# One attention and state-space layer on one core: GpSimd's small steps, ScalarE's function tables, a second place for value weights, and the order of the Toeplitz load

### What is the reference?

```python
h = einsum("bct,bcd->bdt", x, W[condition])            # 32 x 32 tokens, 512 features
q, k, v = h @ Wq + bq, h @ Wk + bk, h @ Wv + bv        # 32 heads of 128
q, k = rms_norm(q, gq), rms_norm(k, gk)                # norm over all 4096 columns
p = softmax(einsum("bhqd,bhkd->bhqk", q, k) / sqrt(128))
x = x + einsum("bhqk,bhkd->bqhd", p, v).reshape(B, S, 4096) @ Wo + bo
# state-space convolution, 64 complex states for each of 32 channels, length 512
dt = exp(log_dt); A = -exp(log_A_real) + 1j * A_imag; dtA = A * dt[:, None]
Ct = C * (exp(dtA) - 1) / A
K = 2 * einsum("hn,hnl->hl", Ct, exp(dtA[:, :, None] * arange(512))).real
y = (causal_conv(x, K) + x * D[:, None]) * (arange(512) < length[:, None])
out = x + y @ kernel + bias + lora(y) + lora_shared(y) # LoRA matrices summed by gate
```

### What was edited?

GpSimd's fourth token sum goes to DVE. The exponential of the state-space part is cut in two, and `combine` for heads 5 to 8 is placed between the pieces; the addition of `bo` to `acc` is cut from two pieces into eight. ScalarE runs Sqrt and Exp once on a small tile `probe` ahead of their use, takes the first scores' Exp two value groups sooner, and runs `tables` behind quad 2 instead of inside it. `wv_raw1` takes the value weights of quad 1, which are loaded and split during quad 0's values. `toep0` is loaded ahead of the LoRA writes. The bodies of `exp_reduce` and `exp_series` are the two halves of the old `exp_in_place`, which still calls both.

```diff
         ((_, x_nat),
          (wo_raw, _, wv_raw),
+         (_, wv_raw1),
          (_, ang, expo, mult, quarter, quarter_pi),
          (_, la_nat, lb_nat),
          (_, a_turn, b_turn),
@@ -155,6 +157,7 @@
          (wo_lo, wo_hi, _, wv_lo, wv_hi, v_sb, p_blocks, attn_hi, attn_lo)) = overlay(
             [gap(76), ("x_nat", [P, G, FEAT], F32)],
             [("wo_raw", [P, QUAD, FEAT], F32), gap(24), ("wv_raw", [P, KC, 512], F32)],
 ...
+            [gap(8), ("wv_raw1", [P, KC, 512], F32)],
 ...
-            def load_v(t):
-                sp.dma_start(wv_raw[:], wv_cols[:, :, bass.ds(t * 512, 512)]).then_inc(wv_in, 16)
+            def load_v(t, tile=wv_raw, done=wv_in):
+                sp.dma_start(tile[:], wv_cols[:, :, bass.ds(t * 512, 512)]).then_inc(done, 16)
 
             def load_o(t, tile):
                 sp.dma_start(tile[:], wo_rows[:, bass.ds(t * QUAD, QUAD), :]).then_inc(wo_in, 16)
@@ -313,9 +317,8 @@
             sp.wait_ge(wlo_ok, HEADS - 1)
             load_v(0)
             sp.wait_ge(p4_mm, HEADS)
+            load_v(1, wv_raw1, wv1_in)
             load_o(0, wo_raw)
-            sp.wait_ge(v_mm, G)
-            load_v(1)
             load_pair(1)
 ...
             sp.wait_ge(turned, 2)
+            sp.wait_ge(soft, 6 * (NQ - 1) + 1)
+            sp.dma_start(toep0[:], bass.AP(kpad.tensor, 0, [[1, P], [PADL, 16], [1, 512]])).then_inc(toep_in0, 16)
 ...
+            gp.memset(probe[:], 1.0).then_inc(probe_ok, 1)
 ...
-            token_sums(3)
 ...
+            def exp_reduce(x, k, poly):
 ...
+            def exp_series(x, k, poly):
 ...
+            combine(5, 1, 96)
             step(gp.memset(sm("t2"), -1.0))
             step(gp.tensor_tensor(sm("rden"), sm("den"), sm("t2"), ALU.pow))
+            combine(6, 0, 128)
             step(gp.tensor_copy(sm("ex"), sm("xr")))
-            combine(5, 1, 96)
-            exp_in_place(sm("ex"), sm("t0"), sm("t1"))
-            combine(6, 0, 128)
+            exp_reduce(sm("ex"), sm("t0"), sm("t1"))
+            combine(7, 1, 128)
+            exp_series(sm("ex"), sm("t0"), sm("t1"))
+            combine(8, 0, 160)
             pool.wait_ge(bo_in, 16)
             pool.wait_ge(acc_in, 16)
-            for n in range(2):
-                gp.tensor_tensor(acc[:, 4 * n:4 * n + 4, :], acc[:, 4 * n:4 * n + 4, :], repeat(bo_rows[:], 1, 4),
-                                 ALU.add).then_inc(acc_set, 1)
-                combine(7 + n, 1 - n, 128 + 32 * n)
-            combine(9, 1, 160)
-            with pool.Fori(5, HEADS // 2) as i:
+            for g in range(G):
+                gp.tensor_tensor(acc[:, g, :], acc[:, g, :], bo_rows[:], ALU.add).then_inc(acc_set, 1)
+                combine(9 + g, (g + 1) % 2, 32 * ((9 + g) // 2) + 32)
+            combine(17, 1, 288)
+            with pool.Fori(9, HEADS // 2) as i:
                 for j in range(2):
                     combine(i * 2 + j, j, i * 32 + 32)
 ...
-                act.wait_ge(t_ok, 13 + n)
+                act.wait_ge(t_ok, 9 + n)
+                act.wait_ge(t3_ok, n + 1)
 ...
+            extract(HEADS - 2)
             square_k(HEADS - 1, 1)
-            extract(HEADS - 2)
 ...
-                act.wait_ge(wv_in, t * 16 + 16)
+                act.wait_ge(wv_in, t * 16)
                 act.wait_ge(v_mm, t * G)
                 sc.activation(wv_hi[:].rearrange("p c n -> p (c n)"), wv_raw[:].rearrange("p c n -> p (c n)"),
                               ACT.Copy).then_inc(wvhi_ok, 1)
 
             value_out(0, 0)
             extract(HEADS - 1)
-            value_out(0, 1)
+            act.wait_ge(probe_ok, 1)
+            sc.activation(probe[:], probe[:], ACT.Sqrt).then_inc(probe_done, 1)
             act.wait_ge(norm, 1)
             sc.activation(var_k[:], inv_norm[:], ACT.Sqrt).then_inc(std_ok, 1)
-            for g in range(2, 6):
+            act.wait_ge(probe_done, 1)
+            sc.activation(probe[:], probe[:], ACT.Exp).then_inc(probe_done, 1)
+            for g in range(1, 4):
                 value_out(0, g)
             exp_scores(0)
-            for g in range(6, G):
+            for g in range(4, G):
                 value_out(0, g)
-
-            def quad(t, tables=False, first=False):
-                attn_out(t, range(4))
-                if first:
-                    split_v(1)
-                attn_out(t, range(4, 8))
+            act.wait_ge(wv1_in, 16)
+            act.wait_ge(v_mm, G)
+            sc.activation(wv_hi[:].rearrange("p c n -> p (c n)"), wv_raw1[:].rearrange("p c n -> p (c n)"),
+                          ACT.Copy).then_inc(wvhi_ok, 1)
+
+            def tables():
+
+                act.wait_ge(ang_ok, 1)
+                sc.activation(sm("thx"), sm("xr"), ACT.Tanh, scale=0.5).then_inc(fn_ok, 1)
+                sc.activation(ang[:], ang[:], ACT.Sin).then_inc(fn_ok, 1)
+                sc.activation(expo[:], expo[:], ACT.Exp).then_inc(fn_ok, 1)
+
+            def quad(t):
+                attn_out(t)
+                if isinstance(t, int) and t == 0:
+                    act.wait_ge(wvlo_ok, 2)
                 split_o(t)
                 for g in range(5):
                     value_out(t + 1, g)
-                if tables:
-                    act.wait_ge(ang_ok, 1)
-                    sc.activation(sm("thx"), sm("xr"), ACT.Tanh, scale=0.5).then_inc(fn_ok, 1)
-                    sc.activation(ang[:], ang[:], ACT.Sin).then_inc(fn_ok, 1)
-                    sc.activation(expo[:], expo[:], ACT.Exp).then_inc(fn_ok, 1)
                 exp_scores(t + 1)
                 for g in range(5, G):
                     value_out(t + 1, g)
 
-            quad(0, first=True)
+            quad(0)
             split_v(2)
             quad(1)
             split_v(3)
-            quad(2, tables=True)
+            quad(2)
+            tables()
 ...
-            for n, (chunks, tok) in enumerate(((CH1, 0), (CH1, 1), (CH2, 1), (CH2, 0))):
+            b11, b12, b21, b22 = (mix_f[:, chunks, HALF * n + 3 * P:HALF * n + HALF] for chunks in (CH1, CH2) for n in range(2))
+            dve.wait_ge(mixf_ok, 4)
+            dve.wait_ge(mixhi_ok, G)
+            v.tensor_tensor(b11, b12, b11, ALU.subtract).then_inc(t3_ok, 1)
+            dve.wait_ge(t3_ok, 1)
+            v.tensor_tensor(b12, b22, b12, ALU.subtract).then_inc(t3_ok, 1)
+            v.tensor_tensor(b22, b22, b11, ALU.subtract).then_inc(t3_ok, 1)
+            dve.wait_ge(t3_ok, 3)
+            v.tensor_tensor(b21, b21, b22, ALU.subtract).then_inc(t3_ok, 1)
+
+            def t_low(n):
+
+                chunks, tok = ((CH1, 0), (CH1, 1), (CH2, 1), (CH2, 0))[n]
                 dve.wait_ge(thi_ok, n + 1)
                 v.tensor_tensor(t_lo[:, chunks, halves(tok)], mix_f[:, chunks, halves(tok)],
 ...
+            for n in range(3):
+                t_low(n)
+            dve.wait_ge(gqk_ok, 1)
+            post("c11", 0, 0)
+            t_low(3)
+            post("u2", 0, 0)
+            split_lo(1, 1)
+            for part in ("u4", "c12", "c22", "u3"):
+                post(part, 0, 0)
 ...
+            split_v(1, raw=wv_raw1)
 
             def attn_out(t, units=range(8)):
 
@@ -1391,7 +1428,7 @@
                     accumulate(t, (3 + c,), first)
                 accumulate(t, (7,), first)
 
-            dve.wait_ge(acc_set, 2)
+            dve.wait_ge(acc_set, G)
```

More of the change, by code:

```diff
@@ L104, in build_program @@
         d_rows = sb("d_rows", [CA, 32])
+        probe = sb("probe", [P, 1])
         gate_b = sb("gate_b", [P, G, NLORA])
@@ L193, in build_program @@
         mix_mm, mixhi_ok, mixlo_ok, mixf_ok = (sem(n) for n in ("mix_mm", "mixhi_ok", "mixlo_ok", "mixf_ok"))
-        t_ok, thi_ok, tlo_ok = sem("t_ok"), sem("thi_ok"), sem("tlo_ok")
+        t_ok, t3_ok, thi_ok, tlo_ok = sem("t_ok"), sem("t3_ok"), sem("thi_ok"), sem("tlo_ok")
         gqk_ok = sem("gqk_ok")
@@ L205, in build_program @@
         kern_mm, kern_ok, kern_d, kpad_out = sem("kern_mm"), sem("kern_ok"), sem("kern_d"), sem("kpad_out")
-        kzero_ok, d_zero = sem("kzero_ok"), sem("d_zero")
+        kzero_ok, d_zero, probe_ok = sem("kzero_ok"), sem("d_zero"), sem("probe_ok")
+        probe_done = sem("probe_done")
         vk_mm, vq_mm, var_ok, std_ok, norm = (sem(n) for n in ("vk_mm", "vq_mm", "var_ok", "std_ok", "norm"))
         bo_in, acc_in, acc_set = sem("bo_in"), sem("acc_in"), sem("acc_set")
-        wv_in, wo_in = sem("wv_in"), sem("wo_in")
+        wv_in, wv1_in, wo_in = sem("wv_in"), sem("wv1_in"), sem("wo_in")
         wvhi_ok, wvlo_ok, wohi_ok, wolo_ok = sem("wvhi_ok"), sem("wvlo_ok"), sem("wohi_ok"), sem("wolo_ok")
@@ L346, in _ @@
                              b_turn[quadrant(q)].rearrange("r g c o -> r (g c) o")).then_inc(lora_out, 16)
-            sp.wait_ge(soft, 6 * (NQ - 1) + 1)
-            sp.dma_start(toep0[:], bass.AP(kpad.tensor, 0, [[1, P], [PADL, 16], [1, 512]])).then_inc(toep_in0, 16)
             sp.wait_ge(shared_out, 16 * 8)
@@ L443, in exp_in_place @@
             def exp_in_place(x, k, poly):
+                exp_reduce(x, k, poly)
```

(24 more changed lines are left out.)

### What did one profiled run look like?

One profiled execution on the slowest core, in us unless ns is written; L12 is line 12 of the kernel. 1 busy time (PEld: TensorE's weight loads), 2 busy tenths in 40 slices (PEclk: granted clock), 3 DMA queues, 4 the chain that ended last, 5 costly groups with the idle time before them and its releaser, 6 DMA issues.

```text
span 915.6 us, 12324 instructions
## 1 busy us (share of the span) xinstructions
PE 867.8 (95%) x4529; PEld 721.0 (79%) x4529; DVE 576.1 (63%) x637; ACT 377.8 (41%) x492; POOL 437.6 (48%) x426
## 2 busy tenths in 40 slices
PE   5699799999999999998799999999999999997998
PEld 4587688888888888877688888788888888886466
DVE  4776687777777777776755644675484755452421
ACT  3555455555555555563422215232231414124200
POOL 5989952222222222110899900729999994001400
PEclk9999899999999999999899999999999999999899
DMA  5124111111111111210011010141501011618301
GB/s 167 47 58 132 44 46 46 46 46 46 46 46 46 46 46 46 69 47 10 37 47 47 19 67 7 46 92 46 92 9 62 24 47 49 228 55 254 75 20 73
DMA packets 77473, 56.50 MB, mean 62 GB/s; under 512 B 25494, under 2 KB 60662, under 8 KB 77318
## 3 DMA queue, kind: packets, MB, share of 16 engines
q1 hardware_dynamic: 76480, 55.67, 20.8%
q10 hardware_dynamic: 966, 0.48, 0.2%
HBM read 52.32 MB, written 3.82 MB: 61 GB/s over the span
## 4 chain that ended last, share of the span: by engine, by line
PE 81%; POOL 8%; DVE 4%; ACT 2%; DMA 2%; issue 2%; SPq 1%; ACTq 0%; POOLq 0%; DVEq 0%
PE psum L623 12%; PE psum L625 12%; PE psum L624 12%; PE psum L669 9%; PE psum L671 9%; PE psum L670 9%; PE psum L763 6%; PE psum L702 5%; PE psum L867 2%; DMA toep<-kpad_dram 2%; PE psum L896 1%; POOL w_raw L393 1%; POOL small L456 1%; SPq L343 1%; PE psum L918 1%
## 5 line engine op out<-in xcount | busy, mean ns | idle before, releaser
L392 POOL TENSOR_TENSOR w_raw<-w_raw 128x256 f32<-128x256 f32 x32 | 27.2, 848 | 191.2 <-DMA w_raw<-in_wk 190.8
L1377 DVE TENSOR_TENSOR acc<-psum,acc 128x512 f32<-128x512 f32 x64 | 44.2, 691 | 100.2 <-PE psum L625 100.1
L623 PE MATMUL psum<-wv_hi,mix_hi 128*128 128x512 f32 x256 | 100.9, 394 | 6.1 <-DVE wv_lo L1256 3.2
L669 PE MATMUL psum<-t_hi,w_hi 128*128 128x512 f32 x256 | 102.6, 401 | 2.4 <-DVE qk_sb L1223 1.3
L625 PE MATMUL psum<-wv_hi,mix_lo 128*128 128x512 f32 x256 | 100.4, 392 | 0.0
L624 PE MATMUL psum<-wv_lo,mix_hi 128*128 128x512 f32 x256 | 100.2, 391 | 0.0
L670 PE MATMUL psum<-t_lo,w_hi 128*128 128x512 f32 x256 | 99.8, 390 | 0.0
L671 PE MATMUL psum<-t_hi,w_lo 128*128 128x512 f32 x256 | 99.7, 390 | 0.0
L1077 ACT ACTIVATE attn_hi<-psum,params 128x512 fp32r<-128x512 f32 x64 | 43.3, 688 | 116.1 <-PE psum L763 115.9
L669 PE MATMUL psum<-mix_hi,w_hi 128*128 128x512 f32 x192 | 77.1, 402 | 12.1 <-DVE w_lo L1174 8.6
L623 PE MATMUL psum<-wo_hi,attn_hi 128*128 128x512 f32 x224 | 87.3, 390 | 0.0
(11 more groups left out here) (229 smaller groups left out, 1913.8 us busy)
## 6 DMA issues: line engine op xcount, KB each, us to landing
w_raw<-in_wq SPq DMA_DIRECT2D x32, 256.0 KB, 2.9
w_raw<-in_wk SPq DMA_DIRECT2D x32, 256.0 KB, 3.2
wv_raw<-in_wv SPq DMA_DIRECT2D x8, 1024.0 KB, 5.5
toep<-kpad_dram SPq DMA_DIRECT2D x2, 4096.0 KB, 15.1
wo_raw<-in_wo SPq DMA_DIRECT2D x7, 1024.0 KB, 5.4
x_nat<-in_x SPq DMA_DIRECT2D x4, 512.0 KB, 6.3
acc<-in_x SPq DMA_DIRECT2D x1, 2048.0 KB, 10.8
out_dram<-o_stage SPq DMA_DIRECT2D x8, 256.0 KB, 2.0
```

The source lines that it names most:

```text
L623: mm(out, lh, rh, start=(n == 0), stop=False)
L669: mm(bank(n), wh, hi[:, c, tok], start=(i == 0), stop=False)
L1377: v.tensor_tensor(acc[:, g, :], bank(6 + g % 2), acc[:, g, :], ALU.add).then_inc(acc_ok, 1)
```

### How fast was the old version?

| what | value |
|---|---|
| median of 3 runs | 920.33 us (920.03 to 920.75) |
| the profiled execution | 917.44 us, span 915.6 us |
| TensorE matmul busy | 867.8 us (95%), mean granted clock 0.983 |
| DVE, ScalarE, GpSimd busy | 576.1, 377.8, 437.6 us |
| GpSimd, combination for head 6 (L392 to L397) | 97.46 to 101.50 us |
| GpSimd, the power of L476 | 76.16 us, lasting 5.47 us |
| ScalarE, table load for Sqrt, and for Exp | at 416.79 and at 427.67 us, 1.28 us each |
| TensorE matmuls of head 6 (L669 to L671) | 0.43 us apart from 108.73 us, 0.23 us apart from 111.60 us |
| TensorE, 64 matmuls of L763 in quad 1 | at 494.58 us, lasting 7.14 us |
| DVE, `a_turn` at L1403 | 818.66 us |
| DMA, `toep0` | 832.10 us, lasting 14.39 us |

### Did it help?

Faster: a run takes 3.1% less time than it did.

| | before | after |
|---|---|---|
| median | 920.18 us | 891.56 us (890.15 to 893.53) |
| ratio | | 0.9692, interval 0.9671 to 0.9713 |
| the profiled execution | 917.44 us, span 915.6 | 890.15 us, span 888.4 |
| TensorE clock, mean | 0.983 | 0.996 |

The medians are of four runs each; the 920.33 us given further up for the kernel before is of three of them. The changed kernel is 28.6 us faster (920.18 less 891.56), and its profiled execution is 27.2 us shorter in span.

What follows compares the result with a forecast made beforehand. TensorE was taken to set the pace, busy 95% of the span, with about 43 us of waits and low-clock matmuls. Gains of 11, 9, 4 and 7 us summed to 31 us, giving 889 us, range 883 to 899.

Steps and rivals of the forecast that it cites:

- the start: Beginning of the kernel: with one token sum off GpSimd, head 0 starts about 1 us earlier.
- function tables: ScalarE's tables moved behind the value groups: TensorE's 2.9 us wait and the slow matmuls after it go, 4 us.
- Toeplitz load: Convolution: load issued first lands some 11 us sooner; 4.6 us of wait goes, first 64 matmuls run faster, 7 us.
- head phase: Heads 5 and 6: earlier weight combinations remove most of 8.6 us of w_lo waits and slow matmuls; 11 us with earlier start.
- first softmax: Quad 0: p_blocks wait of 5.7 us shrinks below 1, most of 3.2 us for wv_lo goes; 9 us in all.
- slow matmuls: First 32 matmuls on p_blocks took 5.88 us, against 7.14 for 64 in the next quad; regain about 1 us.
- The other side: End: later tables delay GpSimd's LoRA sums, LoRA copies queue behind the 4 MB load; over 35 us, 925 us; slower 0.02.

### Why the prediction came out right, and which of its terms did not

The change took the kernel from 920.18 to 891.56 us. The forecast was 889 us, in a range of 883 to 899.

**Main cause: GpSimd's weight combinations for heads 5 and 6 no longer come late.** In the kernel before, GpSimd made the one for head 5 behind a power of 5.47 us, and the one for head 6 behind an exponential of some 11 us, both on tiny tiles. TensorE stood still for 2.1 and 4.8 us, waiting for the low part of each head's weights (w_lo), and the first matmuls after each wait ran at the lower clock: the two heads took 15.35 and 17.99 us instead of the 11.32 of every other one, 10.7 us too much. With GpSimd's new order alone the kernel took 908.68 us against 918.63, and the scores of the last head began 10.5 us sooner. With the start alone (a token sum moved to DVE, the first head reordered) it took 913.45 us against 918.63, the scores of the last head began 2.3 us sooner, and TensorE kept 7.4 us of waits for w_lo. With GpSimd's addition to acc in eight pieces alone it took 915.97 us against 918.21, and both waits stayed (2.11 and 3.55 us); the scores behind them began 2.5 us sooner. So GpSimd's order is the cause of the largest part, over a third of the whole gain (10.5 of 28.6 us); most of that is the place of the combinations, and up to 2.5 us can be the smaller additions. The gains by function tables and Toeplitz load, further down, are read from the traces of the two kernels; no run has either of them alone. Where both were left out, TensorE still waited 2.9 us for v_sb and 4.2 to 4.5 us for the load.

**The head phase was forecast at 11 us; it gave 12.8.** The mechanism was right: the combination for head 6 ended at 88.0 us instead of 101.5, ahead of need, and 0.9 us is left of the 8.6 us for w_lo. Mis-sized was the start, put at 1 us: the scores of head 0 came 3.1 us sooner. The reordered start gave 2.1 to 2.4 us of that wherever else it was run (alone, and in two variants of the changed kernel). There the granted clock between 24 and 34 us was 0.83, as in the kernel before; in the trace of the changed kernel it was 1.00, and the remaining 0.7 us or so go with that. These 0.7 us are no part of the 12.8: in the two variants the scores of head 30 began at 387.99 and 388.11 us, as in the changed kernel (388.05), which waited 0.9 us for w_lo where they waited 0.2 and 0.4. So 12.8 is 10.5 of GpSimd's order and 2.3 of the start.

**The first softmax was forecast at 9 us; it gave 2.8. This is the term that failed.** The step said that the table loads leave the chain, that the waits for the probabilities (p_blocks) and for the second value weights (wv_lo) go, that some slow matmuls go with them (1 us), and that DVE's split of those weights, now ahead of the low parts of the attention output (attn_lo), costs some 2 us. The waits went: TensorE began quad 0's attention output after 0.8 us of waiting, at 419.2 instead of 438.1 us. But the split took 7.82 us, where four such pieces took 2.5 us in a quiet stretch. The probabilities release GpSimd's table work too, in either kernel. Before, the split began 8.5 us after that release, behind GpSimd's two largest operations, and even there took 4.17 us; now it began 3.0 us after it, in the middle of them (3.80 and 3.10 us, on `ang` and `expo`). TensorE waited 6.4 us for the first attn_lo, and then ran 32 matmuls in 5.99 us instead of 3.81. With GpSimd held back until the split was done, and nothing else altered, the split took 2.50 us, the wait fell to 1.1 us, quad 1 came 7.5 us sooner and the kernel took 885.2 us, against 918.63 of the kernel before on the same chip. 2.8 and 7.5 are 10.3 us: the forecast 9 was there to be had. What it is above 9 fits the slow matmuls, which the step put too low: 5.88 us for 32 against 7.14 for 64 is 2.3 us too much, not 1, and with GpSimd held back both halves ran at full speed (3.81 and 3.84 us). With the split moved behind four attn_lo, beside the working GpSimd, the split still took 5.40 us and quad 1 came 3.6 us sooner. Both the place and the neighbour cost, and the neighbour more.

The Trainium skill's page "SBUF — State Buffer", section "SBUF: two separate sides", says that DVE and GpSimd share one pair of ports as an exclusive lock: of an operation of DVE with two inputs in SBUF and one of GpSimd that reads SBUF, the one that starts first holds the ports for its whole instruction, and the other is blocked. The traces agree, most plainly in the kernel before: GpSimd's addition ran from 101.45 to 106.00 us, DVE's w_lo began at 103.26 and ended at 107.88, 1.9 us after the addition, near the 2.02 us that it takes in a quiet stretch. attn_lo, which reads PSUM and one tile in SBUF, took 0.68 us apiece beside the GpSimd work of the changed kernel.

**The function tables were forecast at 4 us and gave 4.8.** Behind quad 2's value groups, Tanh, Sin, Exp and their two loads ran from 559.1 to 565.4 us, and ScalarE, after one split of value weights, then waited until 581.3. TensorE's wait of 2.9 us for the values (v_sb) and the eight or so slow matmuls behind it are gone. The page "ScalarE: Activation LUTs" of the Trainium skill, section "What ACT_TABLE_LOAD costs", gives about 1283 ns for a load and about 1380 ns more for a drain. The load agrees, at 1.28 us each time; the drain does not appear: in the kernel before, v_sb ended at 416.77 us, the load began at 416.79, and Sqrt at 418.08.

**The Toeplitz load was forecast at 7 us and gave 5.2.** It was issued at 800.55 instead of 832.10 us, 11 us of that by its place and 20 by the stages before. TensorE no longer waits for it, and the first 64 convolution matmuls took 4.51 us instead of 7.17. What the sum left out is the next wait in line: TensorE stood 1.9 us for the last blocks of x2p, the convolution's other operand, which the load had hidden. The 16 LoRA writes to a_scr behind it took 16.0 us to issue instead of 8.0, and no wait for them appears.

**The last stage was forecast at nothing and gave 1.6 us, which isn't shown to be the change's.** The 32 LoRA products took 8.83 us in the kernel before and 7.14 in the changed one; in the changed kernel they took 8.83 again with GpSimd held back, and 7.14 with the split moved behind four attn_lo. They follow the same wait of 2.0 us in each of them; the granted clock in that stretch was 0.86 and 0.84 in the slow cases and 1.00 in the quick ones. In the three kernels with a part of the change alone they were slow as well (8.79 to 8.83 us). What decides it stays open.

**The other side did not come.** The feared late LoRA sums were there in time: DVE's a_turn ran at 798.2 us, straight after attn_lo, without waiting.

In sum: 31 us forecast. The softmax gave 6.2 less and the Toeplitz load 1.8 less; the heads gave 1.8 more, the tables 0.8, the last stage 1.6. That is 27.2 us of span, and 28.6 in the medians. The total came out close by luck in part, because a miss of 6 us was met by smaller ones of the other sign.

### What carries over to other kernels?

When an engine off the critical path serves it now and then, put its urgent pieces ahead of long chains of small steps: here an order of work on GpSimd, with next to nothing removed, was worth 10 us. When a change makes something ready earlier or moves an operation, list what its neighbour will be doing at that moment: GpSimd's largest operations had run beside work that they did not slow (attn_lo), and now met one that they did. Price an operation from the stretch in which it will stand: 2.5 us in a quiet one, 4.17 us at its old place, 7.82 us at the new one. Price a removed wait at the distance to the next wait behind it, and add the slow matmuls that followed it.

### What did the runs show of the hardware?

- DVE operations with both inputs in SBUF were held up by a GpSimd operation under way: four pieces took 2.49 to 2.50 us in a quiet stretch, and 4.17, 5.40 and 7.82 us beside GpSimd, longest where its operations were longest (3.80 and 3.10 us). It goes the other way too: in the kernel before, a GpSimd product on 128x32 elements, 0.25 us elsewhere, began at 87.98 us beside a w_lo under way (87.85 to 89.88) and took 2.01 us.
- Waits of TensorE from 2.9 to 6.4 us were mostly followed by matmuls at the lower of the two levels of the clock, 1.2 instead of 2.4 GHz (0.43 us apart instead of 0.23 after the wait of 4.8 us), and some 2 us were lost on top of the wait. Not always: after 3.2 us for wv_lo in the kernel before (450.77 us), and after 3.1 us at the start of the changed one (26.12 us), the granted clock stayed at 1.00. After waits of about 2 us it varied as well: in the kernel before, head 5 took 15.35 us, with 2.12 us of wait; in the one with eight pieces 13.72 us, with 2.11 us of wait.
- GpSimd took 5.47 us for a power on 128x32 elements, where its additions and products of that size took 0.2 to 0.3 us when nothing held them up.
